# One graph layer: the front with six one-hot slots, two bank pairs and five early runs; the shift-times-w1 sum on VectorE

## The chip, the cores and the metric

One core of one Trainium2 chip runs the kernel. The metric is the device time of one execution in microseconds (us); less is better.

## The reference, cut to what matters

```python
xn = layernorm(x)                                  # x: 1250 x 1024, float32
x  = x + gnn(xn, W, a, src, dst) + mix(xn)         # 20000 edges
x  = x + quantised_ffn(layernorm(x))

def gnn(x, W, a, src, dst):
    h = x @ W;  al = h @ a_l;  ar = h @ a_r
    e = exp(-leaky_relu(al[src] + ar[dst], 0.1))
    return elu(segment_sum(e[:, None] * h[dst], src) / (segment_sum(e, src)[:, None] + 1e-5))

def mix(x):
    x2 = layer_norm(x, ln1_g, ln1_b)
    q, k, v = x2 @ wq + bq, x2 @ wk + bk, x2 @ wv + bv          # 16 heads of 64
    qp, kp = [cos, sin](q @ proj / 8), [cos, sin](k @ proj / 8)  # 256 wide
    x = x + (qp @ (kp.T @ v)) @ wo + bo
    x2 = layer_norm(x, ln2_g, ln2_b)
    return x + relu(x2 @ w1 + b1) @ w2 + b2
```

Everything is kept to float32 accuracy: a matrix product is three products of high and low parts. The edges enter as counts: how many edges go from node s to node d, a 1250 x 1250 table. The product x2 @ w1 is made from a normalised z whose scale is folded into w1; the shift ln2_b @ w1 is a vector of 512 numbers that joins b1.

## The kernel before, in words

`count_and_second_norm` is the front. It does three things at once on a core of five engines, each with its own queue of instructions in written order, coupled by semaphores.

*Counting.* The edges come sorted by destination in 160 chunks of 125. The count table is made in 20 windows of 125 rows (two windows a block of destinations, one for each half of the sources). For each window the chunks that may touch it form a range that is read from a table on the chip (`load_span`), so the loops over chunks run over registers, `HOT` = 3 chunks a turn; a window has at least six chunks, and there are 198 chunk visits in all. For each visit VectorE compares an iota with the edge's numbers and writes two one-hot tiles: hot_s (125 x 628, line 471) and hot_k (125 x 125, line 473). There are three slots of them, and the slot of a chunk is a Python number; only the chunk's place in `ends` is in a register. TensorE (line 572) multiplies hot_k by hot_s in two pieces of 314 columns, adding up in PSUM (`p_cnt`, two window buffers in banks 4 to 7), and gives the slot back (`s_used`). ScalarE copies the window's counts out (line 339), and SyncE stores them.

*The second norm.* ScalarE takes the statistics of ten row tiles (lines 326 to 330); GpSimd works the factors out for all ten at once in 26 small steps (`inverse_root` and its surroundings, lines 290 to 318); ScalarE normalises a tile (344), TensorE turns it (534, banks 2 and 3), ScalarE applies scale and bias (355) and keeps the high part (360), VectorE the low part (450). `AFTER` says that tile w - 1 is turned after window w.

*The first products.* `RUNS` puts pieces of runs (line 551, three matmuls for each of eight k) between the windows: three runs of the values of head pair 0 (`THIRDS` of the 1250 columns) in banks 0, 1 and 2, and the first half of the first key run in bank 0. `keep_values` copies them.

`linear_attention_and_node_features` is the next stage. TensorE finishes key run 0, does key runs 1 and 2 and the value transposes (1702) and phases (1718), and then goes into a loop over head pairs. The projection matrix is loaded and prepared by GpSimd at its start (lines 1164 to 1184); line 1718 waits for that.

`project_attention` is a later stage: ten products of 48 matmuls (line 2155), one for each row tile. Product i waits for the low part of its attention tile (`attention_lo`, line 130) and for x1 of tile i - 2. Behind product 1 stands the sum of shift times w1: 32 float32 products of a 128 x 128 piece of w1 with one column (line 2166, two passes each, so 64 loads and matmuls); VectorE adds the bias. The sum is wanted before the transposes behind product 6. On VectorE, add(0) is followed by eight w1 low parts (line 2127), the low part of attention tile 2 standing after the fifth.

## Time and profile before

| | us |
|---|---|
| median of 3 runs | 1202.63 (1201.58 to 1202.72) |
| span of the profiled execution | 1195.7 |
| TensorE matmuls busy in it | 1142.4 (96%) |
| VectorE busy | 744.3 (62%) |
| ScalarE busy | 706.0 (59%) |
| GpSimd busy | 325.4 (27%) |

The profiled execution is known by its span, from its first to its last instruction; what lies around it is in the time of a run and not in the span. Busy shares are averages over stages that have different limits. A matmul's row is longer than what it takes of the engine when others follow closely, since they are pipelined. Instructions that only move or add registers, branch or wait are not busy time; the listing of one source line shows them with the queue's name, as DVEq.

### The profile page before, as it was taken

The page shows a single profiled execution, that of the slowest core. Times are in us where ns is not written, and L with a number is a line of the kernel's source. Part 1 is how long each engine was busy: PE and PEld are TensorE (multiplying, and loading weights), DVE is VectorE, ACT ScalarE, POOL GpSimd, SP SyncE. Part 2 cuts the span into 40 slices and gives each one's busy share as a digit, 9 for nine tenths or more (in the row PEclk, how much of TensorE's full clock was granted, in tenths as well). Part 3 has the DMA queues.
Part 4 walks back from the last instruction along what each step waited for, and adds up shares of the span by engine and source line. Part 5 has one row for each costly group of instructions (what it writes and reads, how often), then busy time and mean ns, then how long its engine had stood idle before and what let it go on. Part 6 is the DMA issues. An engine that isn't in the chain of part 4 may idle for free. (4 is left out here: it accounts for less than half of the span.)

```text
span 1195.7 us, 19300 instructions
## 1 busy us (share of the span) xinstructions
PE 1142.4 (96%) x6673; PEld 1006.1 (84%) x6673; DVE 744.3 (62%) x1291; ACT 706.0 (59%) x1080; POOL 325.4 (27%) x294
## 2 busy tenths in 40 slices
PE   4899899999999999999899999999989999999997
PEld 2456699999999999999778778999978788887884
DVE  7998645656556565566774777777764222655646
ACT  8686277878777877777875343333344432554544
POOL 1300133324242424242122110666615331211100
PEclk9999999999999999999999999999998999999999
DMA  8001220202020202020637467233253323612103
GB/s 230 17 27 32 71 52 2 74 0 74 0 74 0 74 0 74 0 74 1 196 123 231 140 201 206 66 91 90 80 192 103 104 71 121 191 35 70 35 1 104
DMA packets 73893, 99.47 MB, mean 83 GB/s; under 512 B 27560, under 2 KB 54984, under 8 KB 73325
## 3 DMA queue, kind: packets, MB, share of 16 engines
q1 hardware_dynamic: 70378, 86.11, 25.3%
q0 software_dynamic: 3456, 12.58, 3.3%
q8 instruction: 36, 0.59, 0.2%
q14 instruction: 23, 0.19, 0.1%
HBM read 77.04 MB, written 21.63 MB: 83 GB/s over the span
## 5 line engine op out<-in xcount | busy, mean ns | idle before, releaser
L1173 POOL TENSOR_TENSOR cos_sin_lo<-cos_sin,cos_sin_hi 125x1024 fp32r<-125x1024 f32 (+1 forms) x40 | 95.5, 2388 | 225.7 <-ACT cos_sin_hi L1285 225.7
L1676 PE MATMUL rows_in_psum<-x,mix_hi_q 128*128 128x416 f32 (+1 forms) x384 | 103.9, 351 | 0.0
L1676 PE MATMUL rows_in_psum<-x,mix_hi_k 128*128 128x416 f32 (+1 forms) x376 | 102.7, 354 | 0.0
L1780 PE MATMUL rows_in_psum<-x,xt_hi 128*125 128x512 f32 x320 | 100.8, 396 | 0.0
L874 PE MATMUL rows_in_psum<-h_hi,a_lo 125*125 125x342 f32 x300 | 96.3, 321 | 4.6 <-POOL a_lo L707 2.9
L572 PE MATMUL rows_in_psum<-hot_s,hot_k 125*125 125x314 bf16 x396 | 88.7, 331 | 12.5 <-DVE hot_k L473 11.2
L874 PE MATMUL rows_in_psum<-h_lo,a_hi 125*125 125x342 f32 x300 | 95.8, 319 | 0.0
L874 PE MATMUL rows_in_psum<-h_hi,a_hi 125*125 125x342 f32 x300 | 95.7, 319 | 0.0
L1676 PE MATMUL rows_in_psum<-x,mix_hi_v 128*128 128x416 f32 (+1 forms) x336 | 91.3, 353 | 0.0
L572 PEld LDWEIGHTS rows_in_psum<-hot_s,hot_k 125*125 125x125 bf16 x396 | 42.4, 141 | 56.8 <-DVE hot_k L473 55.7
L1285 ACT ACTIVATE cos_sin_hi<-cos_sin 125x1024 fp32r<-125x1024 f32 (+1 forms) x80 | 83.7, 1046 | 8.7 <-PE rows_in_psum L1758 6.9
L471 DVE TENSOR_SCALAR hot_s<-iota_s,ends 125x628 bf16<-125x628 f16 x198 | 75.0, 379 | 10.5 <-PE rows_in_psum L572 6.4
L1508 DVE TENSOR_SCALAR whole_turns<-rows_in_psum 125x512 f32<-125x512 f32 (+1 forms) x80 | 54.5, 681 | 40.2 <-PE rows_in_psum L1728 38.0
L2155 PE MATMUL rows_in_psum<-wo_rest,at_hi 128*125 128x512 f32 x280 | 76.1, 393 | 0.0
L1270 ACT ACTIVATE cos_sin<-part_turn 125x512 f32<-125x512 f32 (+1 forms) x80 | 49.9, 623 | 44.1 <-DVE part_turn L1510 43.0
L1676 PEld LDWEIGHTS rows_in_psum<-x,mix_hi_q 128*128 128x128 f32 x384 | 72.1, 188 | 0.7
L1676 PEld LDWEIGHTS rows_in_psum<-x,mix_hi_k 128*128 128x128 f32 x376 | 71.5, 190 | 0.7
L1780 PEld LDWEIGHTS rows_in_psum<-x,xt_hi 128*125 128x125 f32 x320 | 59.5, 186 | 13.8
L1780 PE MATMUL rows_in_psum<-x,xt_lo 128*125 128x512 f32 x160 | 65.4, 409 | 5.2 <-DVE x L1518 5.1
L1676 PE MATMUL rows_in_psum<-x,mix_lo_k 128*128 128x416 f32 (+1 forms) x188 | 67.0, 357 | 2.4 <-PEq L159 2.4
L1514 DVE TENSOR_TENSOR cos_sin_lo<-cos_sin,cos_sin_hi 128x1000 fp32r<-128x1000 f32 (+1 forms) x40 | 63.1, 1577 | 8.3 <-ACT cos_sin_hi L1285 7.8
L1676 PE MATMUL rows_in_psum<-x,mix_lo_q 128*128 128x416 f32 (+1 forms) x192 | 67.7, 352 | 0.3 <-DVE xt_lo L1536 0.3
(342 smaller groups left out, 3085.2 us busy)
## 6 DMA issues: line engine op xcount, KB each, us to landing
x_in<-in_x_dram SPq DMA_DIRECT2D x31, 448.0 KB
attn_dram<-attn_t SPq DMA_DIRECT2D x8, 625.0 KB, 3.9
at_in<-attn_dram SPq DMA_DIRECT2D x10, 500.0 KB, 4.5
x_in<-gnn_dram SPq DMA_DIRECT2D x10, 448.0 KB
mix_in_v<-in_L_mix_wv_dram SPq DMA_DIRECT2D x8, 512.0 KB, 6.1
mix_in_k<-in_L_mix_wk_dram SPq DMA_DIRECT2D x8, 512.0 KB, 4.8
mix_in_q<-in_L_mix_wq_dram SPq DMA_DIRECT2D x8, 512.0 KB, 7.0
f_in<-in_L_ffn_w_gate_dram POOLq DMA_DIRECT2D x8, 512.0 KB, 4.3
```

What stands on the lines that cost most here:

```text
L471: dve.tensor_scalar(hot_s[:, slot, :], iota_s[:], ends[:, at, 0:1].rearrange("p a b -> p (a b)"), None, ALU.is_equal)
L572: last = pe.matmul(p_cnt[0:T, t % TURNS, n, 0:w], hot_k[:, slot, 0:T], hot_s[:, slot, a:a + w], start=start, stop=(stop and n == 0))
L874: last = pe.matmul(p_o[0:T, i % 2, n, 0:H_COLS], stationary(left, i, d), right[:, d, cols], start=(d == 0 and m == 0), stop=(d == NT - 1 a ...
L1173: pool.tensor_tensor(full(cs_lo, k), full(cs, k), f32(full(cs_hi, k)), ALU.subtract).then_inc(s_cslo[0], 1)
L1270: act.activation(step_view(cs, k, 1), rows(part, k), ACT.Sin, scale=TWO_PI)
L1285: act.activation(full(cs_hi, k), full(cs, k), ACT.Copy).then_inc(s_cshi, 1)
L1508: dve.tensor_scalar(flat(whole, k), flat(p_p, k), MAGIC, -MAGIC, ALU.add, ALU.add).then_inc(s_whole, 1)
L1514: dve.tensor_tensor(full(cs_lo, k), full(cs, k), f32(full(cs_hi, k)), ALU.subtract).then_inc(s_cslo[1], 1)
L1676: last = pe.matmul(p_w[:, n, 0:w], left[which][:, k, :], right[:, k, a:a + w], start=(k == 0 and m == 0), stop=(k == K8 - 1 and m == 2))
L1780: last = pe.matmul(p_h(i)[:, n, :], left[i % 2][:, k, :], right[:, k, n * 512:(n + 1) * 512], start=(k == 0 and m == 0), stop=(k == K8 - 1 ...
L2155: last = pe.matmul(p_o[i % 2][0:T, n, :], left[i % 2][:, k, :], right[:, n * 512:(n + 1) * 512], start=(k == 0 and m == 0), stop=(k == K8 ...
```

## The change

The one-hot tiles get six slots, in two groups of three; which group is in use is held in two registers (`now`, `following`) on VectorE and on TensorE, swapped through a third after every turn of three chunks, and every access to hot_s and hot_k takes its slot from them. The factors are worked out in two groups, for tiles 0 to 3 and 4 to 9. Tiles 1, 3 and 5 are turned in banks 0 and 1, the others in 2 and 3 (`TURNED` says after which window). Five runs are done in the front, in banks 0 and 1: the three value runs and the key runs 0 and 1, whose results are kept in the front (key run 1's in the next stage). The transpose of the bias columns goes ahead of window 0. Some tables move to other places in memory. In the later stage the shift times w1 is summed over k on VectorE, two of eight steps in each of four tiles, and TensorE sums the 128 rows of the result with a column of ones behind product 5.

```diff
 HOT = 3
+SLOTS = 2 * HOT
...
+        hot_s = over_lo.put("hot_s", [T, SLOTS, S_WIDTH], BF16)
+        hot_k = over_lo.put("hot_k", [T, SLOTS, 128], BF16)
...
+        def p_x2(i):
+            return core.psum[:, 0:2] if i in OTHER_BANKS else p_t
...
-        AFTER = {w: (w - 1,) if 1 <= w < 1 + NT else () for w in range(WINDOWS)}
-        FIRST_WINDOWS = 2
-
-        RUNS = {6: ((0, 0, 2),), 7: ((0, 2, 4),), 8: ((0, 4, 6),), 9: ((0, 6, 8),), 10: ((1, 0, 2),), 11: ((1, 2, 5),), 12: ((1, 5, 8),),
-                13: ((2, 0, 3),), 14: ((2, 3, 6),), 15: ((2, 6, 8),), 16: ((3, 0, 2),), 17: ((3, 2, 4),)}
-        VALUES_KEPT = {10: 0, 13: 1, 16: 2}
-        KEYS_LOW = 14
+        FIRST_TILES = 4
+        OTHER_BANKS = (1, 3, 5)
+        TURNED = {0: (0, 1), 1: (2, 3), 2: (4,), 3: (5,), 4: (6,), 7: (7,), 8: (8,), 10: (9,)}
+        LOWS = {1: (0, 1), 2: (2,), 3: (3,), 4: (4,), 5: (5,), 6: (6,), 8: (7,), 9: (8,), 11: (9,)}
+
+        V0, V1, V2, K0, K1 = (VALUE, 0), (VALUE, 1), (VALUE, 2), (KEY, 0), (KEY, 1)
+        RUN_BANK = {V0: 0, K0: 1, V1: 0, V2: 0, K1: 1}
+        RUNS = {6: ((V0, 0, 3),), 7: ((V0, 3, 6),), 8: ((V0, 6, 8), (K0, 0, 1)), 9: ((K0, 1, 4),), 10: ((K0, 4, 7),),
+                11: ((K0, 7, 8), (V1, 0, 2)), 12: ((V1, 2, 5),), 13: ((V1, 5, 8),), 14: ((V2, 0, 3),), 15: ((V2, 3, 6),),
+                16: ((V2, 6, 8), (K1, 0, 1)), 17: ((K1, 1, 4),), 18: ((K1, 4, 7),), 19: ((K1, 7, 8),)}
+        ENDED = {8: V0, 11: K0, 13: V1, 16: V2}
+        DONE_AT = {V0: 1, K0: 2, V1: 3, V2: 4, K1: 5}
+        KEYS_KEPT = 12
+        VALUES_LOW, KEYS_LOW = 3, 7
...
+            def factors(at, first, past):
+                cols = slice(first, past)
+                var, rstd, rstd2 = core.var[:, cols], core.rstd[:, cols], core.rstd2[:, cols]
+                pool.wait_ge(s_stat, 3 * past)
+                pool.tensor_scalar(var, var, 1.0 / D, 0.0, ALU.mult, ALU.add).then_inc(s_rstd, 1)
+                pool.wait_ge(s_rstd, at + 1)
+                pool.tensor_scalar(mean_sq[:, cols], var, LN_EPS, 0.0, ALU.add, ALU.add).then_inc(s_rstd, 1)
+                pool.wait_ge(s_rstd, at + 2)
+                inverse_root(at + 2, cols, mean_sq, core.rstd)
...
+            factors(0, 0, FIRST_TILES)
+            factors(RSTD_STEPS, FIRST_TILES, NT)
...
+            act.wait_ge(s_rstd, RSTD_STEPS)
+            normalise(0)
+            normalise(1)
+            keep_counts(0)
+            normalise(2)
+            normalise(3)
+            act.wait_ge(s_gb, 1)
+            affine(0)
+            affine(1)
+            keep_counts(1)
+            mix_high(VALUE)
+            act.wait_ge(s_rstd, 2 * RSTD_STEPS)
+            normalise(4)
+            affine(2)
+            affine(3)
+            keep_counts(2)
+            normalise(5)
+            affine(4)
+            keep_counts(3)
+            normalise(6)
+            affine(5)
+            keep_counts(4)
+            normalise(7)
+            affine(6)
+            keep_counts(5)
+            mix_high(KEY)
+            normalise(8)
+            keep_counts(6)
+            normalise(9)
+            keep_counts(7)
+            affine(7)
+            keep_counts(8)
+            affine(8)
+            keep_run(V0)
+            keep_counts(9)
+            mix_high(QUERY)
+            keep_counts(10)
+            affine(9)
+            for t in range(11, WINDOWS):
                 keep_counts(t)
-                if t == 0:
-                    for which in range(3):
-                        act.wait_ge(core.mix_loaded[which], 16)
-                        act.activation(core.mix_hi[which][:], core.mix_in[which][:], ACT.Copy).then_inc(core.mix_hi_ready[which], 1)
-            act.wait_ge(s_gb, 1)
-            for t in range(FIRST_WINDOWS, WINDOWS):
-                for i in AFTER[t - 1]:
-                    if i + 2 < NT:
-                        normalise(i + 2)
-                    affine(i)
-                if t in VALUES_KEPT:
-                    keep_values(VALUES_KEPT[t])
-                keep_counts(t)
+                if t in ENDED:
+                    keep_run(ENDED[t])
...
                     def onehots(count, chunk, slot):
                         dve.wait_ge(s_used, count)
-                        at = bass.ds(chunk, 1)
-                        dve.tensor_scalar(hot_s[:, slot, :], iota_s[:], ends[:, at, 0:1].rearrange("p a b -> p (a b)"), None,
-                                          ALU.is_equal)
-                        dve.tensor_scalar(hot_k[:, slot, 0:T], iota_k[:, t, 0:T], ends[:, at, 1:2].rearrange("p a b -> p (a b)"),
-                                          None, ALU.is_equal).then_inc(s_hot, 1)
-
-
-                    onehots(dve.snap(done, min_val=0, max_val=DONE_MOST) + 1, first, 0)
+                        at, into = bass.ds(chunk, 1), bass.ds(slot, 1)
+                        dve.tensor_scalar(hot_s[:, into, :].rearrange("p a s -> p (a s)"), iota_s[:],
+                                          ends[:, at, 0:1].rearrange("p a b -> p (a b)"), None, ALU.is_equal)
+                        dve.tensor_scalar(hot_k[:, into, 0:T].rearrange("p a k -> p (a k)"), iota_k[:, t, 0:T],
+                                          ends[:, at, 1:2].rearrange("p a b -> p (a b)"), None, ALU.is_equal).then_inc(s_hot, 1)
+
+                    def slots():
+                        return dve.snap(now, min_val=0, max_val=HOT), dve.snap(following, min_val=0, max_val=HOT)
+
+                    def next_slots():
+                        dve.reg_mov(held, now)
+                        dve.reg_mov(now, following)
+                        dve.reg_mov(following, held)
+
+                    onehots(dve.snap(done, min_val=0, max_val=DONE_MOST) + 1, first, slots()[0])
                     with dve.Fori(first + HOT, past, HOT) as g:
                         before = dve.snap(done, min_val=0, max_val=DONE_MOST)
+                        here, there = slots()
                         for j in range(HOT):
-                            onehots(before + j + 2, g + j, (j + 1) % HOT)
+                            onehots(before + j + 2, g + j, here + (j + 1) if j + 1 < HOT else there)
                         dve.reg_add(done, done, HOT)
+                        next_slots()
                     before = dve.snap(done, min_val=0, max_val=DONE_MOST)
+                    here, there = slots()
                     for j in range(1, HOT):
-                        onehots(before + j + 1, first + j, j)
+                        onehots(before + j + 1, first + j, here + j)
                     dve.reg_add(done, done, HOT)
+                    next_slots()
 
                 window_onehots(0)
                 dve.wait_ge(s_vt, 1)
                 dve.tensor_copy(core.cols[:], p_cols[:, 0:COLUMN_COUNT]).then_inc(s_gb, 1)
-                window_onehots(1)
-                for t in range(2, WINDOWS):
-                    if t == 3:
+                for t in range(1, WINDOWS):
+                    window_onehots(t)
+                    for i in LOWS.get(t, ()):
+                        keep_lo(i)
+                    if t == VALUES_LOW:
                         mix_low(VALUE)
                     if t == KEYS_LOW:
                         mix_low(KEY)
-                    for i in AFTER[t - 2]:
-                        keep_lo(i)
-                    window_onehots(t)
+                    if t == KEYS_KEPT:
+                        keep_key(K0)
...
-            pe.sem_inc(s_used, HOT)
+            pe.sem_inc(s_used, SLOTS)
...
-                if i == 0:
-                    pe.wait_ge(s_gb, 1)
+                before = [n for n in range(i) if (n in OTHER_BANKS) == (i in OTHER_BANKS)]
                 for half in range(2):
-                    if i:
-                        pe.wait_ge(s_x2, 2 * i - 1 + half)
+                    if before:
+                        pe.wait_ge(s_x2, 2 * before[-1] + half + 1)
+                    elif i in OTHER_BANKS and half == 1:
+                        pe.wait_ge(s_gb, 1)
...
-                which, n = (VALUE, KEY)[run // 3], run % 3
+                which, n = run
                 a, w = THIRDS[n]
                 if first == 0:
                     pe.wait_ge(core.mix_lo_ready[which], 1)
-                    if which == VALUE:
-                        pe.wait_ge(s_lo, (a + w - 1) // T + 1)
-                        if n == 2:
-                            pe.wait_ge(s_x2, 2 * NT)
-                    else:
-                        pe.wait_ge(core.values_kept, n + 1)
+                    pe.wait_ge(s_lo, (a + w - 1) // T + 1)
+                    if run == V0:
+                        pe.wait_ge(s_x2, 2 * OTHER_BANKS[-1] + 2)
+                    elif run == K1:
+                        pe.wait_ge(core.keys_kept, 1)
+                    elif which == VALUE:
+                        pe.wait_ge(core.values_kept, n)
...
                     def chunk(count, slot, start=False, stop=False):
                         pe.wait_ge(s_hot, count)
+                        at = bass.ds(slot, 1)
                         for n, (a, w) in enumerate(BANK_PIECES):
-                            last = pe.matmul(p_cnt[0:T, t % TURNS, n, 0:w], hot_k[:, slot, 0:T], hot_s[:, slot, a:a + w], start=start,
-                                             stop=(stop and n == 0))
+                            last = pe.matmul(p_cnt[0:T, t % TURNS, n, 0:w], hot_k[:, at, 0:T].rearrange("p a k -> p (a k)"),
+                                             hot_s[:, at, a:a + w].rearrange("p a s -> p (a s)"), start=start, stop=(stop and n == 0))
                         last.then_inc(s_used, 1)
...
-                            chunk(before + j + 2, (j + 1) % HOT)
+                            chunk(before + j + 2, here + (j + 1) if j + 1 < HOT else there)
                         pe.reg_add(done, done, HOT)
+                        next_slots()
...
-                count_window(0)
-                pe.wait_ge(core.vectors_loaded, 16 * len(COLUMNS))
-                pe.transpose(p_cols[:, 0:COLUMN_COUNT], core.vectors[:], ident[0:COLUMN_COUNT, 0:COLUMN_COUNT]).then_inc(s_vt, 1)
-                for t in range(1, WINDOWS):
+                for t in range(WINDOWS):
                     count_window(t)
-                    for i in AFTER.get(t, ()):
-                        transposes(i)
                     for part in RUNS.get(t, ()):
                         first_run(*part)
+                    for i in TURNED.get(t, ()):
+                        transposes(i)
...
-            key_run(0, 0, half, K8)
             transpose_v(0, 0)
-            key_run(0, 1)
+            key_run(0, 2, 0, 3)
             transpose_v(0, 1)
             pe.wait_ge(s_prep, 5)
             key_phases(0, 0)
-            key_run(0, 2, 0, half)
+            key_run(0, 2, 3, 6)
             transpose_v(0, 2)
             key_phases(0, 1)
-            key_run(0, 2, half, K8)
+            key_run(0, 2, 6, K8)
...
+            def shift_times_w1(k):
+                if k == 0:
+                    dve.tensor_scalar(shift_sum[:], w1_raw(k), b2c[:, k:k + 1], None, ALU.mult).then_inc(s_shift, 1)
+                else:
+                    dve.wait_ge(s_shift, k)
+                    dve.scalar_tensor_tensor(shift_sum[:], w1_raw(k), b2c[:, k:k + 1], shift_sum[:], ALU.mult, ALU.add).then_inc(s_shift, 1)
...
-            dve.wait_ge(s_c, 1)
-            dve.tensor_tensor(core.c1[:], p_c, b1c, ALU.add).then_inc(s_ck, 1)
             for i in range(2, NT):
                 if i > 2:
                     core.attention_lo(dve, i)
                 add(i - 1)
+                if i in (2, 3, 4, 5):
+                    shift_times_w1(2 * i - 4)
+                    shift_times_w1(2 * i - 3)
+                if i == 6:
+                    dve.wait_ge(s_c, 1)
+                    dve.tensor_tensor(core.c1[:], p_c, b1c, ALU.add).then_inc(s_ck, 1)
...
-            for n in range(W1_PARTS):
-                pe.wait_ge(s_raw[2 + n], 32)
-            pe.wait_ge(s_hp, 1)
-            for f in range(F4):
-                for k in range(K8):
-                    last = pe.matmul(p_c[:, f:f + 1], w1_raw(k)[:, f * 128:(f + 1) * 128], b2c[:, k:k + 1], start=(k == 0),
-                                     stop=(k == K8 - 1))
-            last.then_inc(s_c, 1)
+            def sum_of_shift():
+                pe.wait_ge(s_hp, 1)
+                pe.wait_ge(s_ones, 1)
+                pe.wait_ge(s_shift, K8)
+                for f in range(F4):
+                    last = pe.matmul(p_c[:, f:f + 1], shift_sum[:, f * 128:(f + 1) * 128], ones[:], start=True, stop=True)
+                last.then_inc(s_c, 1)
...
+                if i == 5:
+                    sum_of_shift()
```

## Rows read from the trace of the kernel before

**Rows 1.** Busy time by engine in two stretches: us, PE, PEld, DVE, ACT, POOL, clock, DMA share, GB/s.

```profile
16.50:36.50 20.00, 18.85 (x79) 8.87 (x79) 18.93 (x78) 15.69 (x32) 2.96 (x4) 1.00 0.63 145
142.40:146.20 3.80, 3.75 (x12) 3.63 (x13) 1.22 (x1) 0.00 (x0) 1.09 (x3) 0.59 0.31 93
```

**Rows 2.** Timeline of VectorE in window 0: start, us, instruction.

```profile
16.70 0.38 DVE L471 TENSOR_SCALAR hot_s<-iota_s,ends 125x628 bf16<-125x628 f16 x1 [1.80 <-issue]
...
18.26 0.38 DVE L471 TENSOR_SCALAR hot_s<-iota_s,ends 125x628 bf16<-125x628 f16 x1
...
18.94 0.38 DVE L471 TENSOR_SCALAR hot_s<-iota_s,ends 125x628 bf16<-125x628 f16 x1
...
19.40 0.38 DVE L471 TENSOR_SCALAR hot_s<-iota_s,ends 125x628 bf16<-125x628 f16 x1
...
35.36 0.38 DVE L471 TENSOR_SCALAR hot_s<-iota_s,ends 125x628 bf16<-125x628 f16 x1
```

**Rows 3.** Timeline of VectorE in windows 14 and 15.

```profile
124.90 0.38 DVE L471 TENSOR_SCALAR hot_s<-iota_s,ends 125x628 bf16<-125x628 f16 x1
...
125.86 0.38 DVE L471 TENSOR_SCALAR hot_s<-iota_s,ends 125x628 bf16<-125x628 f16 x1 [0.42 <-PE rows_in_psum L572]
```

**Rows 4.** Timeline of TensorE in the late windows.

```profile
112.49 0.16 PE L587 MATMUL rows_in_psum<-zero_rows,zeros 125*125 125x2 bf16 x1
...
116.84 0.16 PE L587 MATMUL rows_in_psum<-zero_rows,zeros 125*125 125x2 bf16 x1
...
139.88 0.17 PE L587 MATMUL rows_in_psum<-zero_rows,zeros 125*125 125x2 bf16 x1
```

**Rows 5.** Who waited for whom, 0 to 146 us: us, times, longest.

```profile
DVE hot_s L471 <- PE rows_in_psum L572: 6.4, 17, 0.9
...
DVE x L450 <- ACT x L360: 3.1, 6, 0.9
...
ACT x_rows L344 <- POOL ln_shift L318: 5.7, 1, 5.7
```

**Rows 6.** Listing of lines 471, 473, 478: ns min/median/max of their register instructions.

```profile
L471 DVEq FUSED_REGOPS  x198: 57/75/75, 16.6 to 138.7; - x198
...
L473 DVEq FUSED_REGOPS  x198: 57/57/64, 16.7 to 138.9; - x198
...
L478 DVEq FUSED_REGOPS  x66: 58/58/98, 16.9 to 136.9; - x66
L478 DVEq COMPARE_BRANCH  x46: 43/56/74, 18.5 to 138.2; - x46
```

**Rows 7.** Timelines of TensorE and GpSimd at the linear attention's start.

```profile
142.46 0.69 PE L1676 MATMUL rows_in_psum<-x,mix_lo_k 128*128 128x418 f32 x1 [2.41 <-PEq L159]
...
151.35 0.36 PE L1718 MATMUL rows_in_psum<-proj_hi,k_lo 128*125 128x256 f32 x1
...
157.82 0.28 PE L1718 MATMUL rows_in_psum<-proj_hi,k_lo 128*125 128x256 f32 x1
...
163.12 0.40 PE L1742 MATMUL rows_in_psum<-cos_sin_lo,v_both 125*128 125x256 f32 x2
...
148.13 0.47 POOL L1184 TENSOR_TENSOR proj_both<-proj_hi 128x128 fp32r<-128x128 f32 x1
159.27 2.41 POOL L1173 TENSOR_TENSOR cos_sin_lo<-cos_sin,cos_sin_hi 125x1024 fp32r<-125x1024 f32 x1 [10.67 <-ACT cos_sin_hi L1285]
```

**Rows 8.** Timelines of TensorE and VectorE round 905 us, and a window.

```profile
904.91 8.90 PE L2166 MATMUL rows_in_psum<-columns,raw_weights 128*128 128x1 f32 x64
913.66 0.77 PE L2155 MATMUL rows_in_psum<-wo_first,at_lo 128*125 128x512 f32 x1
...
907.45 4.98 DVE L2127 SCALAR_TENSOR_TENSOR w_lo<-raw_weights,columns,w_hi 128x512 fp32r<-128x512 f32 x5 [4.22 <-ACT w_hi L2051]
912.35 1.19 DVE L130 TENSOR_TENSOR at_lo<-at_in,at_hi 128x1000 fp32r<-128x1000 f32 x1
...
910.00:920.00 10.00, 10.00 (x40) 8.71 (x41) 6.74 (x11) 6.68 (x11) 5.16 (x9) 0.66 0.23 57
```

161 lines of the change are left out of this document (93 added, 68 removed).

## The prediction, made before the change was run

> **What bounds the kernel now.** I read the page first (engine totals, the 40 slices), then the windows of the first 150 us, then VectorE's and TensorE's timelines there, the waits of VectorE, the listing of single source lines, and last the stretch round 905 us. TensorE is busy 96% of the span, and the 40 slices have it at 9 nearly everywhere; in the first 140 us I ask whether another engine is the limit. In window 0 VectorE is busy 18.93 of 20.00 us [rows 1]. 198 chunks each need one hot_s and one hot_k; their rows overlap, so I take the distance from one hot_s to the next: 0.46 us inside a group of three (18.94 to 19.40), 0.68 us across the edge of the register loop (18.26 to 18.94), and 0.49 us on average over window 0: (35.36 - 16.70)/38 [rows 2]. The last window is counted at 139.88 + 0.17 = 140.05 us [rows 4].
>
> The before adds up by VectorE: 16.7 start; 198 chunks x 0.48 = 95; 19 window edges x 0.5 = 9.5 (a first hot_s 0.96 after the one before it instead of 0.46, 124.90 to 125.86 [rows 3]); twelve low-part subtractions of 1.2 us, which hide the window edge they stand beside, 7; TensorE's late slots 6.4 and ScalarE's late x 3.1 [rows 5]; the column copy after window 0, 2. That is 140 against 140.05, so the model may carry the sum.
>
> **Six slots with addresses in registers.** This is the step that decides. In before the slots are Python numbers and only the place in `ends` is in a register. In the change slot numbers are in registers (`now`, `following`), so each of the two one-hot instructions of a chunk also needs its output address worked out (slot times pitch plus base), and so do both matmuls of a chunk, for weights and for moving data. Per chunk I count two more register instructions on VectorE and four on TensorE; per turn of the loop about two more for reading the two slot numbers and swapping them in three moves.
>
> What does a register instruction cost on VectorE? The listing has one of them ahead of each hot_s and each hot_k, 57 to 75 ns long, one or two at each loop edge and a branch of 56 ns [rows 6]. The loop edge has two more of them than the step inside (the branch and the loop's own bookkeeping in place of one addition) and costs 0.68 - 0.46 = 0.22 where nothing was queued: 0.11 each [rows 2]. On average a turn of three takes 3 x 0.49 = 1.47 us against 3 x 0.46 = 1.38, so 0.09 of the edge's 0.22 shows even with work queued and 0.13 a turn was spare: the spare is used up already, and further register work would come on top. Bounds: nothing (all hidden), to 0.11 us for each of 8 to 10 instructions a turn, 0.37 a chunk. The rows' own 0.057 for 7 a turn is 0.13. I take 0.09 each, nearer to the loop edge than to the bare row, because the row of an instruction leaves out what lies between two: 8 x 0.09/3 = 0.24 a chunk, 0.72 instead of 0.48.
>
> The Trainium skill (Perfetto Trace Analysis, "Per-engine timelines") says the same of such rows: of an instruction that the sequencer handles alone the profiler reports the execution only, and fetch, decode and the push of a semaphore are outside it. By the bare rows the front would end near 150 us (case D below), by that rule later; the loop edge's 0.11 against 0.057 agrees with the rule.
>
> The sum: 16.7 + 198 x 0.72 = 142.6, + 9.5 for window edges = 168.8. The twelve subtractions of 1.2 us now cost nothing: VectorE's datapath needs 0.46 a chunk and is fed one each 0.72, so a window edge and three chunks of feeding cover them. The column copy no longer waits (TensorE transposes the vectors ahead of window 0). ScalarE's lateness, 3.1 us, goes too: its first normalise waits 5.7 us for one chain of 26 GpSimd steps over all ten tiles today [rows 5], and in the change the chain for the first four is done while the statistics still run.
>
> What six slots can give is TensorE's 6.4 us of late slots plus what lies behind it: windows of six chunks take 116.84 - 112.49 = 4.35 us now, with nine matmuls of a run in each, because only three slots are full when the run ends and the other three chunks are made after it [rows 4]. With six slots VectorE alone would set 6 x 0.46 + 0.5 = 3.3 there; with addresses in registers it sets 6 x 0.72 + 0.5 = 4.8, above the 4.35 that it replaces. TensorE in such a window: run 1.74 (nine of the 24 that take 4.6 us, below), chunks 6 x (0.27 + 4 x 0.09) = 3.8 (0.27: two matmuls, by the same 0.19 for 416 columns), together 5.5 if nothing of the register work hides under the run, 4.8 if the window's start does. I add 3 us for all the windows with runs. The front then ends at 172, 32 us later. The moved runs (K0's second half, K1: 36 matmuls) and the second group of factors (26 more GpSimd steps, which end where the one chain ends now, and are first needed for tile 4) lie beside VectorE's work: nothing. If the register cost is not there, the cover is thinner but VectorE is still the limit.
>
> **The start of the linear attention.** 36 matmuls go: twelve at 142.46 mostly at 1.2 GHz and 24 behind them, until 151.35 where the first phases start [rows 7]; they took 3.8 + 4.6 = 8.4 us with their clock. What is late next is the projection: GpSimd ends its preparation at 148.13 + 0.47 = 148.6, 6.1 us after TensorE's first matmul of the stage, and that chain (a load, four GpSimd steps) does not move against the stage's start. TensorE has nine matmuls and two transposes ahead of it, some 3.5 us at 1.2 GHz (12 took 3.8), waits until 6.1, then phases 0.8, nine matmuls 1.7, transposes and phases 1.15, six matmuls 1.15: the third phases at 10.9 instead of 157.82 - 142.46 = 15.4. That is 4.4 us; the low part of the sines (its 2.41 us from 159.27, against its first use at 163.12) comes 2.7 us earlier only, which gives back about 0.2. I take 4 (bounds 0 and 8.4).
>
> **The shift times w1.** 64 loads and matmuls of one column, 8.90 us from 904.91, go from TensorE, and 8 come in behind product 5: 8 x 8.76/64 = 1.1. But the product behind the old ones starts at 913.66, right after at_lo of its tile ends at 912.35 + 1.19 = 913.54 [rows 8]. That at_lo stands behind five w1 subtractions on VectorE, they behind ScalarE's, these behind an x tile; nothing of it is changed. So TensorE waits 8.6 us for at_lo where it now multiplies, and the gain is 0, not 8.8. The clock is 0.66 in 910 to 920 in before, where columns of one went by, and I expect no better after an idle stretch. The eight sums on VectorE (at most 1.0 us each, by the 4.98 us in which five w_lo of that size and form ran, waits included [rows 8]) come two to a product of 48 matmuls, whose 11 us hold only two VectorE instructions of 1.2 us now. The four late products cost TensorE 1.1 where it is full: +1.1 (bounds -9 and +2).
>
> **Sum.** +32 - 4 + 1 = +29 on the profiled span of 1195.7: 1224.7. The median of the runs, 1202.63, stands 6.9 above that span, in which nothing changes: 1231.6.
>
> **Rivals.**
> *A, faster: the register work hides.* If VectorE's added address work costs under 0.11 us a chunk (0.04 an instruction; 16.7 + 9.5 + 198 x 0.59 = 143), the front ends no later than 143 and the -4 and +1 decide. With no cost: 16.7 + 198 x 0.47 + 5 of window edges + 14.4 subtractions + 2 = 131, nine us early, with -4 and +1 that is -12: 1191. For it: the bare rows are short, VectorE's datapath is shown busy 95% of window 0, and three slots do cost stalls. Against it: the loop edge, which is visible through a busy datapath.
> *B, slower still: TensorE's own addresses bind.* If its four register instructions a chunk don't hide under a run, a window of six chunks takes 6.4 (5.5 and its edge 0.9) instead of 4.8: 1.6 x 9 late windows, plus a few us in the middle, +15: 1247. If its clock stood at the lower of its two levels there, as it does for part of 142.4 to 146.2 (0.59 [rows 1]) after 2.41 us of idling, the runs would double: the same size.
> *C, the shift sum pays:* at_lo is not what product 2 waits for and -8.8 comes out; 1231.6 - 8.8 = 1223 with the front as forecast.
> *D, the bare rows are right,* 0.13 a chunk: 198 x 0.61 gives 147 + 3 for the front, +10 - 3 = +7: 1210.
>
> **How the numbers follow.** Forecast (0.08 to 0.11 an instruction, 1216 to 1246) 0.54; A 0.25, and values between it and no change; B 0.06; C 0.04; D 0.11. The range must take in D, most of B and the upper part of A: 1188 to 1250, with the forecast's own range 1216 to 1246 beside it, since cases of both signs count. About 0.2% (2.4 us) is what a measurement of this kernel can tell from no change. Faster 0.25, within it 0.05, slower 0.70.
>
> **What would show it.** In the trace of after: hot_s to hot_s in window 0 at 0.72 on average (0.47 for A), the last window counted near 172 (131 for A), more register instructions listed at the one-hot lines; VectorE no longer waiting for slots; TensorE waiting some 2 us for the projection at the start of the next stage; an idle stretch of TensorE of 8 to 9 us at the point that is 905 now. Wrong it is if windows of six chunks get shorter than 4.35 us, or if TensorE goes on at once behind product 1.

## The result: 2.2% slower, and the profile after

The changed kernel takes 1227.85 us (median of 4 runs, 1227.71 to 1229.29), the kernel before 1202.11 in the same comparison: the ratio is 1.022, with a 95% interval of 1.0198 to 1.0242, or 25.7 us. The profiled execution of after spans 1226.1 us against 1195.7: 30.4 more. The two differences disagree because single executions of the kernel before lie far apart (1197.6 to 1207.5 us over the runs of this study) and the profiled one was among the short ones. What lies around the span is 2 to 3 us in either kernel.

I set the times of the same instruction side by side in the two traces. In the first count matmul the change is 10.1 us late, in the last window 30.8, in the first phases of the linear attention 28.0, and it stays at 27.3 to 28 until `project_attention`, whose last product is 29.6 late; the end of the span is 30.4 late. So there are three places to look at: the start, the windows and the tail.

**The windows.** Stretches of the kernel after; the columns are those of [rows 1]: stretch and length, then busy time of PE, PEld, DVE, ACT and POOL, granted clock, DMA share, GB/s.

```profile
16.50:36.50 20.00, 8.07 (x31) 4.79 (x31) 9.46 (x37) 18.23 (x34) 9.78 (x32) 1.00 0.64 152
27.40:51.80 24.40, 20.30 (x79) 12.01 (x80) 17.66 (x69) 7.95 (x14) 8.89 (x26) 0.86 0.04 11
925.00:945.00 20.00, 13.01 (x49) 10.02 (x48) 11.12 (x15) 10.17 (x16) 9.62 (x9) 0.79 0.36 102
```

The first line answers [rows 1]: VectorE, busy for 18.93 of these 20 us before, is busy for 9.46. In the second, all of window 0, it is busy for 17.66 of 24.40 and TensorE for 20.30: neither is a full engine any more, though both have work.

**TensorE's start, and its late windows**, from its timeline (start, us, instruction, idle time before it and what ended it):

```profile
13.86 0.22 PE L590 MATMUL rows_in_psum<-ident,span 20*1 20x20 f32 x2 [4.32 <-DVE span L488]
25.29 0.33 PE L629 MATMUL rows_in_psum<-ident,vectors 60*128 60x60 f32 x1 [11.21 <-DMA vectors<-in_L_mix_b_dram]
27.40 2.50 PE L651 MATMUL rows_in_psum<-hot_s,hot_k 125*125 x8 [1.78 <-issue]
...
139.70 0.21 PE L677 MATMUL rows_in_psum<-zero_rows,zeros 125*125 125x2 bf16 x1
...
143.26 0.98 PE L651 MATMUL rows_in_psum<-hot_s,hot_k 125*125 x4 [0.45 <-DVE hot_k L531]
144.08 0.21 PE L677 MATMUL rows_in_psum<-zero_rows,zeros 125*125 125x2 bf16 x1
...
170.65 0.17 PE L677 MATMUL rows_in_psum<-zero_rows,zeros 125*125 125x2 bf16 x1
```

The transpose of the vectors now stands ahead of window 0, and it waits 11.21 us for a DMA; the 78 count matmuls of window 0 stand behind it in TensorE's order. A window of six chunks takes 144.08 - 139.70 = 4.38 us, 4.35 before [rows 4]. The last window is counted at 170.65 + 0.17 = 170.8.

**VectorE in window 0**, from its timeline (answers [rows 2]; the first line is the last one-hot that it makes ahead of TensorE):

```profile
19.72 0.38 DVE L529 TENSOR_SCALAR hot_s<-iota_s,ends 125x628 f16 x1
...
28.43 0.38 DVE L529 TENSOR_SCALAR hot_s<-iota_s,ends 125x628 f16 x1 [8.16 <-PE rows_in_psum L651]
...
29.41 0.38 DVE L529 TENSOR_SCALAR hot_s<-iota_s,ends 125x628 f16 x1 [0.43 <-PE rows_in_psum L651]
...
29.93 0.38 DVE L529 TENSOR_SCALAR hot_s<-iota_s,ends 125x628 f16 x1
...
30.42 0.38 DVE L529 TENSOR_SCALAR hot_s<-iota_s,ends 125x628 f16 x1
...
31.40 0.38 DVE L529 TENSOR_SCALAR hot_s<-iota_s,ends 125x628 f16 x1 [0.43 <-PE rows_in_psum L651]
```

A turn of three takes 31.40 - 29.41 = 1.99 us, 0.66 a chunk, against 1.47 before. The next nine turns take 1.98 or 1.99 each. Inside the group the step grew by little, 0.46 to 0.49 and 0.52; over the loop edge it grew from 0.68 to 0.98. There the two slot numbers are read and swapped. The 8.16 us ahead of 28.43 are the early wait: by 19.72 VectorE has filled all six slots.

**Register instructions**, from the listing of the source lines (ns min/median/max; answers [rows 6]):

```profile
L529 DVEq FUSED_REGOPS  x284: 53/93/123, 16.3 to 169.3; - x142
L529 DVEq ALU_OP  x92: 40/40/40, 17.1 to 167.9; - x92
...
L531 DVEq FUSED_REGOPS  x198: 93/93/111, 16.5 to 169.4; - x198
...
L543 DVEq FUSED_REGOPS  x66: 92/148/154, 16.6 to 166.6; - x66
...
L548 DVEq FUSED_REGOPS  x46: 170/170/170, 18.4 to 168.2; - x46
...
L651 PEldq FUSED_REGOPS  x396: 51/65/84, 27.3 to 170.4; - x198
L651 PEldq ALU_OP  x132: 32/32/36, 28.0 to 170.2; - x132
```

At the two one-hot lines there were 2 register instructions a chunk, now there are (284 + 92 + 198)/198 = 2.9, and each is longer (median 93 instead of 75 and 57 ns): 2.7 more in a turn of three, where the prediction had counted eight. Lines 543 and 548 are the head and the foot of the register loop; the swap of the slot numbers has no row of its own, so I take it to be in the row of line 548. Their counterparts of before are line 478 with 58 ns [rows 6] and this one:

```profile
L482 DVEq FUSED_REGOPS  x46: 53/53/53, 18.4 to 138.1; - x46
```

So the new register work shows as longer rows more than as more of them. Summed in the trace over one turn of window 0, VectorE's register rows are 11 with 0.63 us before and 14 with 1.16 us after: 0.53 more, as much as the turn grew. On TensorE's line there are (396 + 132)/198 = 2.7 a chunk, where before had none.

**Who waits for whom** (us in total, times, longest; the last line from the stretch behind 170 us, the others from the first 175 us; answers [rows 5]):

```profile
DVE hot_s L529 <- PE rows_in_psum L651: 27.9, 42, 8.2
...
PE rows_in_psum L651 <- DVE hot_k L531: 15.5, 33, 0.8
...
PE rows_in_psum L629 <- DMA vectors<-in_L_mix_b_dram: 11.2, 1, 11.2
DVE hot_s L529 <- issue: 9.0, 26, 2.1
...
PE rows_in_psum L1804 <- POOL proj_both L1270: 3.4, 1, 3.4
```

By the labels the two engines each wait for the other: VectorE for slots, in spite of six of them (27.9 us, 8.2 of these once, at the start), and TensorE for one-hots. Experiment 5 asks what the first label is worth. ScalarE's wait of 5.7 us for the factors is gone, as forecast.

**The tail**, from the timelines of TensorE and VectorE (answers [rows 8]):

```profile
933.13 1.10 PE L2256 MATMUL rows_in_psum<-wo_rest,at_hi 128*125 128x512 f32 x4
941.22 1.22 PE L2256 MATMUL rows_in_psum<-wo_first,at_lo 128*125 128x512 f32 x2 [6.99 <-DVE at_lo L131]
...
939.98 1.19 DVE L131 TENSOR_TENSOR at_lo<-at_in,at_hi 128x1000 fp32r<-128x1000 f32 x1
```

Where 64 matmuls of one column stood, TensorE idles for 7 us, until at_lo ends at 941.17; product 2 then begins at a granted clock that averages 0.79 over 925 to 945. It takes 13.85 us (941.22 to 955.07), 12.65 before (913.66 to 926.31), and the late matmuls behind product 5 take 0.8.

### The profile page after: what moved, and what is told of

It reads as the page before. It is cut to its first block and busy times, and to the rows that moved or that the text cites. A ratio compares the mean times of both kernels' runs of the same rounds, so it can differ in the third digit from the quotient of the medians.

```text
span 1226.1 us, 20012 instructions
## 1 busy us (share of the span) xinstructions
PE 1139.0 (93%) x6617; PEld 1011.0 (82%) x6617; DVE 755.4 (62%) x1299; ACT 706.3 (58%) x1080; POOL 331.6 (27%) x321
## 5 line engine op out<-in xcount | busy, mean ns | idle before, releaser
L651 PE MATMUL rows_in_psum<-hot_s,hot_k 125*125 x396 | 89.0, 340 | 24.0 <-DVE hot_k L531 15.5
L651 PEld LDWEIGHTS rows_in_psum<-hot_s,hot_k 125*125 x396 | 55.4, 142 | 56.6 <-issue 47.6
L529 DVE TENSOR_SCALAR hot_s<-iota_s,ends 125x628 f16 x198 | 75.9, 384 | 37.2 <-PE rows_in_psum L651 27.9
L1762 PE MATMUL rows_in_psum<-x,mix_hi_k 128*128 128x416 f32 (+1 forms) x352 | 95.6, 353 | 0.0
L1762 PEld LDWEIGHTS rows_in_psum<-x,mix_hi_k 128*128 128x128 f32 x352 | 66.6, 189 | 0.6
L2256 PEld LDWEIGHTS rows_in_psum<-wo_rest,at_hi 128*125 128x125 f32 x280 | 53.1, 190 | 13.4
```

The source lines that it names most:

```text
L529: dve.tensor_scalar(hot_s[:, into, :].rearrange("p a s -> p (a s)"), iota_s[:], ends[:, at, 0:1].rearrange("p a b -> p (a b)"), None, ALU. ...
L651: last = pe.matmul(p_cnt[0:T, t % TURNS, n, 0:w], hot_k[:, at, 0:T].rearrange("p a k -> p (a k)"), hot_s[:, at, a:a + w].rearrange("p a s ...
L1762: last = pe.matmul(p_w[:, n, 0:w], left[which][:, k, :], right[:, k, a:a + w], start=(k == 0 and m == 0), stop=(k == K8 - 1 and m == 2))
L2256: last = pe.matmul(p_o[i % 2][0:T, n, :], left[i % 2][:, k, :], right[:, n * 512:(n + 1) * 512], start=(k == 0 and m == 0), stop=(k == K8 ...
```

## The experiments

My theory after the two traces: the slots in registers cost some 0.17 us a chunk, the early transpose of the vectors about 10 us at the start, and the moved runs and the shift sum nothing. All kernels below are timed beside the kernel before, whose median was 1199.7 to 1202.6 in the four sets; I compare ratios, times 1200.

**1. The vectors' transpose back behind window 0.**

```diff
-            pe.wait_ge(core.vectors_loaded, 16 * len(COLUMNS))
-            pe.transpose(p_cols[:, 0:COLUMN_COUNT], core.vectors[:], ...)
...
                     count_window(t)
+                    if t == 0:
+                        pe.wait_ge(core.vectors_loaded, 16 * len(COLUMNS))
+                        pe.transpose(p_cols[:, 0:COLUMN_COUNT], core.vectors[:], ...)
```

> Only the transpose of the vectors goes back behind window 0, where the kernel before has it; six slots in registers, moved runs and the shift sum stay. Theory: the first count matmul waits for the vectors' DMA (27.4 us instead of 17.3), and nothing later catches this up, so the time falls by about 10, from 1227.9 to 1218, and the first count matmul comes back to 17 to 18 us. Rival 1: the ten us are caught up by TensorE, because VectorE fills its six slots in that time and is ahead: then the time falls by at most the three chunks that six slots keep, some 2 us, to 1226. Rival 2, the prediction's own model: nothing (1228), the column copy then waits for window 0 again, 0.5 more at most.

Measured: 1221.91 us, ratio 1.0172 (1.014 to 1.0204): 5.8 us less than the change (1.022; the two intervals overlap a little, so the size is rough), between the theory and its first rival. The first count matmul is back at 17.15, 10.2 earlier, but the last window only 6.7 (163.98). Window 0 takes 26.1 us instead of 24.3, because in the change VectorE has six chunks ready when TensorE arrives; window 1 takes 13.8 instead of 12.0, with VectorE's column copy waiting 1.3 again. The wait of 11.2 us thus costs about 6.

**2. The same wait alone, on the kernel before** (its transpose of the vectors moved ahead of window 0, nothing else).

```diff
+            pe.wait_ge(core.vectors_loaded, 16 * len(COLUMNS))
+            pe.transpose(p_cols[:, 0:COLUMN_COUNT], core.vectors[:], ...)
...
                 count_window(0)
-                pe.wait_ge(core.vectors_loaded, 16 * len(COLUMNS))
-                pe.transpose(p_cols[:, 0:COLUMN_COUNT], core.vectors[:], ...)
```

> The kernel before, with the transpose of the vectors ahead of window 0 as in the change, and nothing else of it. Theory: the transpose waits for the vectors' DMA until 27.4 us, every count matmul stands behind it in TensorE's order, and with three slots VectorE can be three chunks ahead at most: 10 us, less three chunks, +8 to +10, 1208 to 1210. The change as a whole gives back 3.5 to 6 of them by its six slots and a better clock; here nothing does. Rival: the vectors' DMA is late in the change for another reason (its order of loads), then 0.

Measured: 1210.55 us, ratio 1.0074 (1.0053 to 1.0094), +8.9. TensorE's timeline in this kernel:

```profile
26.92 0.33 PE L557 MATMUL rows_in_psum<-ident,vectors 60*128 60x60 f32 x1 [12.32 <-DMA vectors<-in_L_mix_b_dram]
28.63 2.75 PE L575 MATMUL rows_in_psum<-hot_s,hot_k 125*125 125x314 bf16 x9 [1.38 <-issue]
```

So the transpose waits until 25 to 27 us in both kernels, and the edit costs 6 us with six slots and 9 with three: the cost is there without the rest of the change.

**3. Only three of the six slots used, addresses still from registers** (behind experiment 1's edit).

```diff
-                dve.reg_mov(following, HOT)      # and the same on pe
+                dve.reg_mov(following, 0)
-            pe.sem_inc(s_used, SLOTS)
+            pe.sem_inc(s_used, HOT)
```

> As the run before, and only three slots are used (the second group starts at slot 0 too and TensorE frees three at the start); every address still comes from registers, with the same register instructions. It measures what six slots give with the addresses dear. Theory: VectorE's and TensorE's sequencers, not the slots, set the pace, so three slots cost 0 to 3 us more in the windows with runs: 1218 to 1221. Rival: six slots do most of the work of covering the runs (nine windows with nine matmuls each, 0.5 to 1.2 us each), then 5 to 11 us more, 1223 to 1229.

Measured: 1234.89 us, ratio 1.0294 (1.0263 to 1.0325), 14.6 over experiment 1. The rival holds and was itself too low (5 to 11): the second three slots are worth 13 to 15 us even with dear addresses. A window of six chunks takes 5.1 us with three slots and 4.4 with six; nine such windows make 6 us of it, and the larger windows give the rest.

**4. The ring of three with slots as numbers, on both engines.**

```diff
-                        at, into = bass.ds(chunk, 1), bass.ds(slot, 1)
-                        dve.tensor_scalar(hot_s[:, into, :].rearrange("p a s -> p (a s)"), iota_s[:],
+                        at = bass.ds(chunk, 1)
+                        dve.tensor_scalar(hot_s[:, slot, :], iota_s[:],
...
-                            onehots(before + j + 2, g + j, here + (j + 1) if j + 1 < HOT else there)
+                            onehots(before + j + 2, g + j, (j + 1) % HOT)
```

> As the run before, but the slots are numbers known when the program is built, on both engines, as in the kernel before: no register instruction for them is left. What remains of the change is the moved runs, the second bank pair, the two groups of factors, the early keys and the shift sum. Theory: the registers cost 198 chunks x 0.12 to 0.18 us, window 0 at 0.62 a chunk goes back to 0.49, and the time falls by 20 to 25 against the ring of three in registers, to 1196 to 1200: the moved runs alone would be a gain of 0 to 5 against the kernel before. Rival: the front is longer for another reason (the moved runs and turns hold TensorE), then it falls by under 8 us.

TensorE's matmuls, which the code above leaves out, lose their registers in the same way. Measured: 1199.27 us, ratio 0.9991 (0.9978 to 1.0004). Against experiment 3 that is 36 us for nothing but where the address comes from and the bookkeeping of it, more than the 20 to 25 I expected; window 0 is back at 19.0 us for 39 chunks, 0.49 a chunk, from 26.1. All the rest of the change (moved runs, second bank pair, two groups of factors, kept keys, shift sum) is worth nothing when taken together; its parts were not run one by one, but for the shift sum (experiment 6). The front ends at 144.6 instead of 139.9, with 36 more of TensorE's matmuls in it that the next stage no longer has.

**5. Registers on one engine only**: first TensorE's, then VectorE's, each on the ring of three.

```diff
                         pe.wait_ge(s_hot, count)
+                        at = bass.ds(slot, 1)
                         for n, (a, w) in enumerate(BANK_PIECES):
-                            last = pe.matmul(p_cnt[...], hot_k[:, slot, 0:T],
-                                             hot_s[:, slot, a:a + w], start=start, ...)
+                            last = pe.matmul(p_cnt[...], hot_k[:, at, 0:T].rearrange("p a k -> p (a k)"),
+                                             hot_s[:, at, a:a + w].rearrange("p a s -> p (a s)"), start=start, ...)
```

For VectorE it is the first part of experiment 4's diff, read backwards.

> As the ring of three with static slots, but TensorE's two matmuls of a chunk take their slots from registers (four register instructions a chunk); VectorE's are static. Theory of the prediction: VectorE's sequencer is what binds (0.24 a chunk by its sum), TensorE's hides: within 3 us of the static ring. Rival: the two sequencers have about the same pace (the trace of the changed kernel has both near 0.66 a chunk), so TensorE alone costs nearly all of it, 15 to 22 us over the static ring; and then the registers on VectorE alone would cost the same, not half.

> As the ring of three with static slots (1199.3), but VectorE's one-hots take their slots from registers and TensorE's matmuls don't. Registers on TensorE alone came to 1224.5, on both to 1234.9. Theory 1, two costs that add up: 1199.3 + (1234.9 - 1224.5) = 1210. Theory 2, the slower of two sequencers sets the pace, and both are nearly equally slow: 1215 to 1225. The prediction's own model (0.24 a chunk, VectorE's alone): 1199.3 + 198 x 0.24 = 1246 or, with the 0.18 of the trace, 1235.

Measured: TensorE's alone 1224.48 us, ratio 1.0198 (1.0174 to 1.0223); VectorE's alone 1230.69, ratio 1.0246 (1.0226 to 1.0267). Over experiment 4 that is +24.8 and +30.6, and +36.4 for both together. The costs don't add up: the slower of two nearly equal sequencers sets most of the pace (by an engine's sequencer I mean its stream of instructions, the register work included). My second theory for VectorE said up to 1225, so it was low by 6, and the prediction's model with the trace's 0.18 (1235) was high by 4. VectorE's timeline with registers on VectorE alone:

```profile
21.19 0.38 DVE L529 TENSOR_SCALAR hot_s<-iota_s,ends 125x628 f16 x1 [0.43 <-PE rows_in_psum L644]
...
21.70 0.39 DVE L529 TENSOR_SCALAR hot_s<-iota_s,ends 125x628 f16 x1
...
22.19 0.40 DVE L529 TENSOR_SCALAR hot_s<-iota_s,ends 125x628 f16 x1
...
23.17 0.38 DVE L529 TENSOR_SCALAR hot_s<-iota_s,ends 125x628 f16 x1 [0.42 <-PE rows_in_psum L644]
```

It is the pattern of after to within 0.01 us: 0.51, 0.49, 0.98. Here TensorE has static addresses and is fast, so the 0.42 us that the row puts down to TensorE at each loop edge is VectorE's own register work: register rows of 148, 99 and 40 ns lie in that gap, from 22.75 to 23.17. The same label in after (27.9 us of waits for slots) therefore can't by itself be read as a shortage of slots.

**6. The shift sum alone, on the kernel before.**

```diff
-            for f in range(F4):
-                for k in range(K8):
-                    last = pe.matmul(p_c[:, f:f + 1], w1_raw(k)[:, f * 128:(f + 1) * 128], ...)
...
+                if i == 5:
+                    sum_of_shift()               # 4 matmuls; eight shift_times_w1 on VectorE
```

> The kernel before with the shift sum of the change alone: 64 matmuls of one column go from behind product 1, eight sums on VectorE and 4 late matmuls come in. Theory: product 2 waits for the low half of its attention tile, which ends 8.6 us after product 1, so nothing is gained, and the late matmuls and a lower clock behind the idle stretch cost 1 to 2: +1 to +2, 1201 to 1202 where the kernel before has 1199.7. Rival C of the prediction: -8.8, 1191.

Measured: 1200.29 us against 1202.2, ratio 0.9988 (0.9977 to 1.0). The small loss that I expected didn't show, it is between nothing and a gain of 3 us; rival C's 8.8 is excluded. Product 2 begins at 912.12 behind 8.51 us of idling for at_lo.

**7. The shift sum with attention tile 2 early.** The low half of the tile hangs on a load that waits for a residual row it doesn't need, and stands behind the w1 parts on ScalarE and VectorE. The edit loads each tile as soon as its buffer is free, and makes both halves first.

```diff
+            sp.wait_ge(s_alo, 1)
+            core.load_attention(sp, 2, 0)
             sp.wait_ge(s_gnn, 1)
...
             for i in range(2, NT):
-                sp.wait_ge(s_alo, i - 1)
+                if i > 2:
+                    sp.wait_ge(s_alo, i - 1)
+                    core.load_attention(sp, i, i % 2)
                 sp.wait_ge(s_x1, i - 1)
-                core.load_attention(sp, i, i % 2)
                 core.load_x(sp, i, i % 2)
...
             residual(0)
-            residual(1)
+            attention_hi(2)
             for k in range(K8):                  # the parts of w1; residual(1) follows them
```

> The shift sum of the change on the kernel before, as the run before, and the attention tiles loaded without the wait for the residual row (their buffer is free earlier), with tile 2 loaded ahead of the stores and its two halves made ahead of the parts of w1 on ScalarE and VectorE; the residual of tile 1 moves behind the parts of w1 on ScalarE. If the low half is what product 2 waits for, TensorE goes on at about 905 instead of 913.7 and the shift sum pays 5 to 8.8: 1191 to 1195. Rival: what product 2 waits for is something else, or the wait moves to product 3 whole (its own tile comes 6 us late in the trace): then within 1.5 of the run before.

Measured: 1190.69 us, ratio 0.9913 (0.9897 to 0.993): 9.0 less than experiment 6. In this kernel VectorE makes at_lo straight behind the first residual row, and TensorE goes on:

```profile
907.95 0.63 PE L2172 MATMUL rows_in_psum<-wo_first,at_lo 128*125 128x512 f32 x2
...
906.20 1.20 DVE L130 TENSOR_TENSOR at_lo<-at_in,at_hi 128x1000 fp32r<-128x1000 f32 x1
907.31 7.54 DVE L2142 SCALAR_TENSOR_TENSOR w_lo<-raw_weights,columns,w_hi 128x512 fp32r<-128x512 f32 x8
```

(This stage starts 3.1 us later in this profile than in that of before.) Product 2 starts 7.8 us earlier against product 0 than in experiment 6 (26.4 us behind it instead of 34.2), so nearly all of the 9.0 arises here. That shows that at_lo was what product 2 waited for, and that the 8.8 us of the removed matmuls were real work with a wait of the same length beside it. The early load without the shift sum was not run; before has TensorE multiplying until 913.66 [rows 8], so it should give about nothing alone.

**8. Six slots as numbers, two groups taken in turn by the windows** (behind experiment 1's edit), and **9. the same with experiment 7's edit.**

```diff
+                    base = HOT * (t % 2)
+                    free = dve.snap(earlier, min_val=HOT, max_val=DONE_MOST)
+                    for j in range(HOT):
+                        onehots(free, first + j, base + j)
                     with dve.Fori(first + HOT, past, HOT) as g:
                         before = dve.snap(done, min_val=0, max_val=DONE_MOST)
                         for j in range(HOT):
+                            onehots(before + (HOT + j + 1), g + j, base + j)
```

> The change's front with the vectors' transpose behind window 0 and six slots whose numbers are known when the program is built: windows take the two groups of three in turn, and VectorE makes the first three chunks of a window as soon as the window before the last is counted, so it can run three chunks ahead of TensorE over a window's edge, with no register instruction per chunk more than the kernel before (four more a window). Against the ring of three with static slots (1199.3). Theory: what binds the late windows (4.35 us for six chunks and nine matmuls) is that VectorE can't work ahead while TensorE runs; six slots make these 3.3 to 3.8, so 5 to 9 windows' worth of 0.5 to 1, 1190 to 1195. With register slots the second group gave 13 us (1234.9 to 1221.9). Rival: the late windows are bound by TensorE's own work (chunks 6 x 0.27 and the run 1.74, with their loads) and nothing comes: 1198 to 1201.

> The run before with the attention tiles early, which took 9.6 us off the shift sum's kernel (1200.3 to 1190.7). The two lie in different stages, 700 us apart. Theory: they add up, so this comes to the run before less 9 to 10: 1181 to 1186 if six static slots pay, 1189 to 1191 if they don't; either way it is faster than both kernels. Rival: the clock or the DMAs of the last stages eat part of it, less than 6 gained over the run before.

Measured: 1200.76 us, ratio 0.9993 (0.9978 to 1.0009), and 1190.64 us, ratio 0.9905 (0.9881 to 0.9929). The two stages add up as expected (10.6 between them), but these six slots gave nothing: late windows of 4.25 us instead of experiment 4's 4.35, and a window 0 of 21.1 instead of 19.0. Experiment 8's windows of six chunks:

```profile
129.78 0.97 PE L635 MATMUL rows_in_psum<-hot_s,hot_k 125*125 125x314 bf16 x6
130.98 1.39 PE L635 MATMUL rows_in_psum<-hot_s,hot_k 125*125 125x314 bf16 x6 [0.22 <-DVE hot_k L531]
132.21 0.16 PE L650 MATMUL rows_in_psum<-zero_rows,zeros 125*125 125x2 bf16 x1
...
130.37 0.39 DVE L529 TENSOR_SCALAR hot_s<-iota_s,ends 125x628 bf16<-125x628 f16 x1 [0.68 <-PE rows_in_psum L635]
```

The count matmuls still come in two lots of six: only three chunks are ready when the run ends at 129.78. Chunks 4 to 6 of a window share their slots with 1 to 3 of the same window, so VectorE waits until TensorE has counted chunk 1. My arrangement had six slots and a lead of three; the null result said nothing on the theory. Experiment 1 less experiment 8 is the nearest thing to the price of the registers in the change itself: 21.5 us, with 5.8 for the early transpose and the rest at nothing. Against experiment 10's slots, with the 10.6 of the attention tile taken out, it is 28.

**10. Six static slots with a lead of six**: the loop has slots 0 to 2, the last three chunks of a window slots 3 to 5 with a semaphore of their own.

```diff
                     with dve.Fori(first + HOT, past, HOT) as g:
                         before = dve.snap(done, min_val=0, max_val=DONE_MOST)
                         for j in range(HOT):
-                            onehots(before + (HOT + j + 1), g + j, base + j)
+                            onehots(s_used, before + (j + 1), g + j, j)
                         dve.reg_add(done, done, HOT)
+                    for j in range(HOT):
+                        onehots(s_last_used, HOT * t + j + 1, first + j, HOT + j)
...
```

> As the run before with all kept (1190.6), but the six static slots are shared out otherwise: the chunks of the register loop turn over slots 0 to 2, the last three chunks of every window have slots 3 to 5 and a semaphore of their own. A window of six chunks then uses each slot once, so VectorE can make all six while TensorE runs the nine matmuls ahead of it; in the two runs with static slots so far it could only be three ahead (it waited 0.6 to 0.8 us for a slot twice in each such window). Only register instructions of TensorE's once a window are new. Theory: what binds these windows is the three slots; they fall from 4.25 to 3.4 to 3.8 us (TensorE's own work: 1.74 for the run, 6 x 0.27), some ten of them: 5 to 8 us less, 1183 to 1186. Rival: TensorE's own work is the bound (the run and its loads with the first loads of the chunks), then 4.1 to 4.3 a window and 1189 to 1191.

On TensorE, which the code above leaves out, the first three chunks go ahead of the loop, so a window of six has no turn of the loop there. Measured: 1184.19 us, ratio 0.9851 (0.9835 to 0.9867), 6.5 less than experiment 9 and the fastest kernel of this study. Its late windows on TensorE:

```profile
126.68 1.79 PE L629 MATMUL rows_in_psum<-hot_s,hot_k 125*125 125x314 bf16 x12
128.30 0.16 PE L648 MATMUL rows_in_psum<-zero_rows,zeros 125*125 125x2 bf16 x1
...
130.12 1.79 PE L629 MATMUL rows_in_psum<-hot_s,hot_k 125*125 125x314 bf16 x12
131.75 0.16 PE L648 MATMUL rows_in_psum<-zero_rows,zeros 125*125 125x2 bf16 x1
```

All twelve matmuls of a window now run in one lot, with no wait, and a window takes 131.75 - 128.30 = 3.45 us instead of 4.25. The front ends at 135.2, 10.1 earlier than in experiment 9; of that 8.5 is left when `project_attention` begins, since TensorE waits 5.2 us for GpSimd's preparations at the start of the stage between, where it waited 2.5 in experiment 9. What the peeled loop on TensorE gives by itself was not run apart from the lead.

## Why the prediction was right in its total, in part by luck, and wrong in two terms

The forecast was 1231.6 with 1216 to 1246 as its own range; measured is 1227.85. The sign and the main cause hold. But two misses of some ten us each, of opposite sign, cancel in the front: from the first count matmul to the last window it grew by 20.7 us where 32 was forecast, and the start, where nothing was forecast, added 10.1. That they cancel is luck. A third miss lies in the step from span to time.

- *What bounds the front* (VectorE by its one-hots): right for before. For after it was half right. TensorE's own register work was held to be hidden, with a chance of 0.06 for rival B; alone it costs 24.8 us, nearly as much as VectorE's 30.6 (experiment 5). It added only 6 because the other sequencer was as slow. Rival B's picture of the late windows (6.4 us each) didn't come.
- *The register term* (0.24 a chunk, 47.5 us): mis-sized. On VectorE alone it is 0.66 - 0.49 = 0.17 in window 0, and 30.6 us in all; case D's 0.13 was nearer. The product 8 x 0.09 had both factors wrong: a turn has three more register rows and not eight, and the turn grew by 1.99 - 1.47 = 0.52 us, most of it in rows that got longer. "The spare is used up already" holds at the edge of the loop, where the rows grew by 0.31 us and the step by 0.30, and fails inside a group of three, where they grew by 0.10 and the step by only 0.03 to 0.06. The Trainium skill (Perfetto Trace Analysis, "Per-engine timelines") says that such a row shows execution only, without fetch, decode and semaphore push. The trace agrees: the 14 rows of a turn fill 1.16 of its 1.99 us. But the prediction used this to price each added row above its length, and there the trace is against it: what the added work costs, 0.52 a turn, is what the rows themselves grew by. The front's 170.8 is above the 150 of the bare rows because these were taken at 57 ns each, and because of TensorE's registers and the early transpose.
- *"The column copy no longer waits"*: this was named as a saving and its other side was missed. The rows of the front [rows 2 to 4] were read from the first hot_s on; nobody asked when the vectors arrive. TensorE waits 11.2 us for their DMA with all of window 0 behind it, which costs about 6 here and 9 on the kernel before (experiments 1 and 2).
- *Windows of six chunks* (4.8): measured 4.4 in five of nine (3.8 to 5.9 in all). The sign of being wrong, under 4.35, shows in one alone, the last, with 3.8 behind one of 4.76. With 0.66 a chunk the same formula gives 6 x 0.66 + 0.5 = 4.5, so this follows the register term. The six slots did more than the prediction allowed: 14.6 us (experiment 3). It had looked for their worth in the stalls of before, 6.4 us [rows 5], but the dearer the one-hots are, the more a lead over the nine matmuls of a run is worth: with slots as numbers it gave 6.5 (experiment 10).
- *Start of the linear attention* (-4): 30.8 at the last window, 28.0 at the first phases, so about -3. GpSimd's preparation ends 179.33 - 173.37 = 6.0 us after TensorE's first matmul, forecast 6.1. TensorE waits 3.4 us for it and not 2, because its matmuls ran faster than the ones at 1.2 GHz that the estimate took [rows 1, 7]: the granted clock is 0.94 from 173.4 to 179.5, where it was 0.59 from 142.4 to 146.2.
- *The shift sum* (gain 0, +1.1 for the late matmuls): the mechanism is right, shown from both sides by experiments 6 and 7. In the profile the tail costs 2.1: 1.2 in product 2, which runs at a clock of 0.80 behind the idle stretch against 0.87 before, and 0.8 in the late matmuls (forecast 1.1). In the times of experiment 6 no cost can be seen.
- *From the span to the time* (+6.9): wrong by about 5. What lies around the span is 2 us; the rest was that the profiled execution of before was a short one. The profiled span grew by 30.4 where +29 was forecast, but 1226.1 + 2 is the time, not + 6.9.
- *Signs named beforehand*: an average of 0.72 from hot_s to hot_s (0.66), the last window near 172 (170.8), more register instructions (yes), VectorE no longer waiting for slots (no by the label, with 27.9 us, though experiment 5 shows that at the loop edge the label stands for register work), some 2 us for the projection (3.4), 8 to 9 us of idling in the tail (7.0 and a matmul's drain).

What stays open: why the executions of the kernel before spread over 10 us, and how the 6 us that both sequencers cost over VectorE's alone divide between lost overlap and the loop edges.

## What to carry to other kernels

Where a loop feeds one small operation after another, an index in a register was not free here even though no engine was full: look at the step over the loop edge, add up the lengths of the register rows of a turn on both sides of a ring, and not only their number, and prefer a layout in which every slot is a number (here: a group of slots for the loop and another for the peeled part). A ring's worth is its lead, not its size; ask which chunk would have to be ready when the other engine comes back. And for every instruction moved forward in a queue, ask when its input lands before asking what it saves.

## What the runs showed that was not expected

- The address alone: the same kernel with the same ring of three takes 1199.3 us with slots as numbers and 1234.9 with slots in registers, 3% of the whole for 198 chunks.
- Register work came as longer rows: 11 rows with 0.63 us a turn before, 14 with 1.16 after, and the turn grew by as much.
- Two sequencers that are both slowed cost +24.8 and +30.6 alone and +36.4 together.
- The wait that the profile labels with TensorE at each loop edge (0.42 to 0.43 us) is there in equal length when TensorE has static addresses, so it marks register work at the edge and no shortage of slots.
- Removing 8.8 us of TensorE's work gave 0 to 3 us alone (1200.3) and 9.0 more together with an earlier load (1190.7).
